# One product of six tiles instead of two of three ahead of the recurrent scans, on eight cores

## The diff under test

One w product now makes the terms of all six tiles of a state column (6,144 columns). The buffer `wb` has room for eight tiles: the product of an even column goes to places 0 to 5, that of an odd column to places 2 to 7. The columns are walked in alternate orders (tiles 2, 3, 4, 5, 0, 1 in an even one, 0 to 5 in an odd one), so that the last two tiles of a column lie outside the places of the next product, which is issued ahead of the column's last scan (J % 6 == 5). The locked background moves to slots with J % 3 == 2. GpSimd waits for the w product once in six tiles; in the other slot for locked work it waits, where there is such work, for the last operation of it (table `AFTER`). To make room, `kdb` is dropped: the tap matrices lie in the f32 arena `fa`, and in the ends of `dtr` and `hb` for the first two time slices. The buffers of the softplus (`SA`, `SR`) go from two to four deep.

```diff
-    wb = sbt("wb", [128, 2 * 3 * TN], BF16)
+    wb = sbt("wb", [128, 8 * TN], BF16)
...
-    kdb = sbt("kdb", [128, 2 * 512])
...
+    def kd_(u, o, k):
+        if u < 2:
+            return sl(hb, KH + k * 128, 128) if o % 2 else sl(
+                dtr, KD + k * 128, 128)
+        return FA(KF + (o % 2) * 512 + k * 128, 128)
+
+    def tile_of(J):
+        j = J % NT
+        return j if (J // NT) % 2 else (j + 2) % NT
...
-            q.wait_ge(s["w"], 2 * (dd - 2))
+            q.wait_ge(s["w"], dd - 2)
...
-            sa, sr = FA(SA + (i % 2) * 512), FA(SR + (i % 2) * 512)
+            sa, sr = FA(SA + (i % 4) * 512), FA(SR + (i % 4) * 512)
...
-            if n >= 2:
-                a.wait_ge(s["dt"], n - 1)
+            if n >= 4:
+                a.wait_ge(s["dt"], n - 3)
...
     def a_exp(a, J):
-        dd, ti = J // NT, J % NT
-        if ti == 0:
+        dd, ti = J // NT, tile_of(J)
+        if J % NT == 0:
...
-    def v_w(v, G):
-        c, g = G // 128, G % 128
-        dd, t3 = G // 2, (g % 2) * 3
-        if g == 0:
+    def v_w(v, dd):
+        c, p = dd // DH, dd % 2
+        if dd % DH == 0:
             front_done(v, 2 * c + 2)
-        if g % 2 == 0:
-            v.wait_ge(s["rdu%d" % (dd % 3)], 16 * (dd // 3 + 1))
-        if G >= 2:
-            v.wait_ge(s["scan"], 3 * (G - 1))
+        v.wait_ge(s["rdu%d" % (dd % 3)], 16 * (dd // 3 + 1))
+        if dd:
+            v.wait_ge(s["scan"], 6 * dd - 2)
         v.tensor_tensor(
-            out=sl(wb, (g % 2) * 3072, 3072).rearrange("p (a b) -> p a b", a=3),
-            in0=AP(dur, (dd % 3) * TN, [[3 * TN, 128], [0, 3], [1, TN]]),
-            in1=sl(bcl, ((c % 2) * 12 + t3) * TN, 3072).rearrange(
-                "p (a b) -> p a b", a=3),
+            out=sl(wb, 2 * p * TN, NT * TN).rearrange("p (a b) -> p a b", a=NT),
+            in0=AP(dur, (dd % 3) * TN, [[3 * TN, 128], [0, NT], [1, TN]]),
+            in1=sl(bcl, (c % 2) * 12 * TN, NT * TN).rearrange(
+                "p (a b) -> p a b", a=NT),
             op=ALU.mult).then_inc(s["w"], 1)
...
         v_w(v, 0)
         for J in range(NT_ALL):
-            v_advance(bg, min(J + 2, NT_ALL - 1), J % 3 == 1)
-            if J % 3 == 1 and J // 3 + 1 < NT_ALL // 3:
-                v_w(v, J // 3 + 1)
+            v_advance(bg, min(J + 2, NT_ALL - 1), J % 3 == 2)
+            if J % NT == NT - 1 and J // NT + 1 < NC * DH:
+                v_w(v, J // NT + 1)
             v_scan(v, J)
...
+    AFTER = {}
+    for ph, _ in PLAN:
+        u = ph[1]
+        if ph[0] == "P":
+            kept = [(3 * o + 5, "wq", 6 * o + 6) for o in range(8)]
+        elif ph[0] == "F":
+            kept = [(FD + 2 * j, "du", 8 * u + j + 1) for j in range(8)]
+        elif ph[0] == "O":
+            kept = [(DN + 7 * k // 2 + 8, "og", 2 * (8 * u + k) + 2)
+                    for k in range(8)] + [(DN + 36, "o_add", 8 * u + 8)]
+        else:
+            kept = []
+        for due, name, n in kept:
+            J = START[ph] + due - 2
+            AFTER[J + (2 - J) % 3] = (name, n)
+
     def g_m(g, J):
-        c, k, ti = J // NJ, J // 3, J % NT
+        c, k, ti = J // NJ, J // NT, tile_of(J)
         g.wait_ge(s["scan"], J + 1)
-        if J % 3 == 0 and k + 1 < NT_ALL // 3:
+        if J % NT == NT - 2 and k + 1 < NC * DH:
             g.wait_ge(s["w"], k + 2)
+        elif J + 1 in AFTER:
+            name, n = AFTER[J + 1]
+            g.wait_ge(s[name], n)
```

More of the change, by code:

```diff
@@ L140, in build @@
     X_, VN, QF, VT = 0, 2048, 3072, 4096
-    SA, SR, DTS, XH = 0, 1024, 2048, 4096
+    SA, SR, DTS, XH = 0, 8224, 2048, 4096
+    KF, KD, KH = 11264, 2064, 2496
     VW = 516
@@ L717, in sync_program @@
             q.wait_ge(s["o_st%d" % i], 64 * NS)
-    MD, DN = 30, 74
+    MD, DN, FD = 30, 74, 77
     TP = 1498 - START[("T", 0)]
@@ L841, in t_rest @@
                 ins = t.matmul(out=bank(q),
-                               lhsT=sl(kdb, (o % 2) * 512 + k * 128, 128),
+                               lhsT=kd_(u, o, k),
                                rhs=vt_rhs(u, o, k), start=(k == 0),
@@ L1271, in taps @@
             for k in range(4):
-                a.activation(out=sl(kdb, (o % 2) * 512 + k * 128, 128),
+                a.activation(out=kd_(u, o, k),
                              in_=idf.ap(), func=AF.Copy,
@@ L1322, in a_rest @@
                     a.wait_ge(s["m"], NJ * (c - 1))
-                    a.wait_ge(s["w"], 128 * (c - 1))
+                    a.wait_ge(s["w"], DH * (c - 1))
                 a.activation(out=sl(bcl, ((c % 2) * 12 + i) * TN + o0, TS),
@@ L1632, in v_rest @@
             n = 8 * u + j
-            yield 77 + 2 * j, True
+            yield FD + 2 * j, True
             v.wait_ge(s["sp"], 3 * n + 3)
@@ L1640, in v_rest @@
             v.tensor_tensor(out=FA(DTS + (j % 4) * 512),
-                            in0=FA(SA + (j % 2) * 512),
-                            in1=FA(SR + (j % 2) * 512), op=ALU.add
+                            in0=FA(SA + (j % 4) * 512),
+                            in1=FA(SR + (j % 4) * 512), op=ALU.add
                             ).then_inc(s["dt"], 1)
@@ L1787, in v_tail @@
         v_tail_sum(v, 15)
-    def v_w(v, G):
-        c, g = G // 128, G % 128
-        dd, t3 = G // 2, (g % 2) * 3
-        if g == 0:
+    def v_w(v, dd):
+        c, p = dd // DH, dd % 2
+        if dd % DH == 0:
             front_done(v, 2 * c + 2)
-        if g % 2 == 0:
-            v.wait_ge(s["rdu%d" % (dd % 3)], 16 * (dd // 3 + 1))
-        if G >= 2:
-            v.wait_ge(s["scan"], 3 * (G - 1))
+        v.wait_ge(s["rdu%d" % (dd % 3)], 16 * (dd // 3 + 1))
+        if dd:
+            v.wait_ge(s["scan"], 6 * dd - 2)
         v.tensor_tensor(
-            out=sl(wb, (g % 2) * 3072, 3072).rearrange("p (a b) -> p a b", a=3),
-            in0=AP(dur, (dd % 3) * TN, [[3 * TN, 128], [0, 3], [1, TN]]),
-            in1=sl(bcl, ((c % 2) * 12 + t3) * TN, 3072).rearrange(
-                "p (a b) -> p a b", a=3),
+            out=sl(wb, 2 * p * TN, NT * TN).rearrange("p (a b) -> p a b", a=NT),
+            in0=AP(dur, (dd % 3) * TN, [[3 * TN, 128], [0, NT], [1, TN]]),
+            in1=sl(bcl, (c % 2) * 12 * TN, NT * TN).rearrange(
+                "p (a b) -> p a b", a=NT),
             op=ALU.mult).then_inc(s["w"], 1)
     def v_scan(v, J):
-        c, j = J // NJ, J % NJ
-        g = j // 3
+        c, j, dd = J // NJ, J % NJ, J // NT
         v.wait_ge(s["exp"], J + 1)
-        if j % 3 == 0:
-            v.wait_ge(s["w"], c * 128 + g + 1)
+        if J % NT == 0:
+            v.wait_ge(s["w"], dd + 1)
         if J >= 3:
@@ L1817, in v_scan @@
             out=sl(hb, (J % 3) * TN, TN), data0=sl(pa, (J % 2) * TN, TN),
-            data1=sl(wb, (g % 2) * 3072 + (j % 3) * TN, TN),
+            data1=sl(wb, (2 * (dd % 2) + tile_of(J)) * TN, TN),
             initial=sl(cy, j, 1) if c % 2 else 0.0,
```

## The computation

```python
uc = lax.conv_general_dilated(ut, dw_kernel, (1,), [(k - 1, 0)], feature_group_count=d, ...)
...
dt = jax.nn.softplus(jnp.einsum('blhr,dr->blhd', dt_x, dt_proj_w) + dt_proj_b)
A = -jnp.exp(A_log)
def step(h, inp):
    dt_t, b_t, c_t, u_t = inp
    a_bar = jnp.exp(dt_t[..., None] * A[None, :, None, :])
    h = a_bar * h + (dt_t * u_t)[..., None] * b_t[:, :, None, :]
    y_t = jnp.einsum('bhds,bhs->bhd', h, c_t)
    return (h, y_t)
```

## The kernel as it stood

| | |
|---|---|
| time, median of 3 runs | 5388.42 us (5386.73 to 5409.18) |
| the profiled execution | 5347.29 us, span 5345.8 us |
| VectorE (DVE) busy | 4864.4 us, 91% of the span, 2,946 instructions |
| ScalarE (ACT) busy | 2799.3 us, 52% |
| GpSimd (POOL) busy | 3311.8 us, 62% |
| TensorE (PE) busy | 3135.7 us, 59% |
| spans of the eight cores | 5330.0 to 5345.8 us |

### One profiled run, no edit

The page is one execution under the profiler, slowest core; times in us unless marked ns, Lnnn a source line. Parts: engine busy times, 40 slices in busy tenths (PEclk is TensorE's granted clock), DMA queues, the critical chain, the costliest instruction groups (busy, mean ns, idle before and its releaser), DMA issues.

```text
span 5345.8 us, 52008 instructions; the slowest of 8 cores (5330.0 to 5345.8 us)
## 1 busy us (share of the span) xinstructions
PE 3135.7 (59%) x10800; PEld 1174.7 (22%) x10800; DVE 4864.4 (91%) x2946; ACT 2799.3 (52%) x4248; POOL 3311.8 (62%) x1600
## 2 busy tenths in 40 slices
PE   4923655633554756557547466575665656655479
PEld 2300211200211222222113122221222222211234
DVE  4199899999999999999999999999999999999954
ACT  4636667645766644444477665444444444444431
POOL 2057667677767666666676766666666666667720
PEclk9955676855675978778759587786877877877679
DMA  8533555522342543444325244444344344433314
GB/s 150 149 100 94 99 134 89 148 53 66 78 123 68 134 105 97 117 110 105 103 68 130 77 99 122 110 109 113 104 110 112 99 121 103 105 114 96 94 59 144
DMA packets 268581, 562.77 MB, mean 105 GB/s; under 512 B 26864, under 2 KB 92272, under 8 KB 267440
## 3 DMA queue, kind: packets, MB, share of 16 engines
q1 hardware_dynamic: 266608, 539.50, 38.8%
q0 software_dynamic: 1664, 19.93, 2.7%
HBM read 495.62 MB, written 103.56 MB: 112 GB/s over the span
## 4 chain that ended last, share of the span: by engine, by line
DVE 47%; issue 22%; PE 13%; ACT 11%; DMA 5%; DVEq 1%; POOL 1%; SPq 1%; ACTq 0%; POOLq 0%
DVE hb L1816 37%; DVE wb L1798 6%; ACT pa L1477 5%; PE pg L841 4%; DMA fa<-g_xn 2%; DMA fa<-xT 1%; PE pg L867 1%; ACT cy L1482 1%; PE pa L1011 1%; PE py L1018 1%; PE pg L887 1%; DVE ba L1674 1%; PE pg L854 1%; PE pg L186 1%; PE pg L916 1%
## 5 line engine op out<-in xcount | busy, mean ns | idle before, releaser
L1890 POOL TENSOR_TENSOR mb<-hb,bcl 128x1024 bf16<-128x1024 f32 x1536 | 3268.9, 2129 | 1804.5 <-DVE wb L1798 1498.0
L1477 ACT ACTIVATE pa<-dtr,cols 128x1024 f32<-128x1024 f32 x1536 | 1716.5, 1118 | 1945.0 <-DVE hb L1816 1938.4
L1061 PE MATMUL py<-mb,sel 128*128 128x512 bf16 x3072 | 1165.3, 485 | 1509.2 <-POOL mb L1890 1418.9
L1816 DVE TENSOR_TENSOR_SCAN hb<-pa,cy,wb 128x1024 f32<-128x1024 f32 x768 | 1760.8, 2330 | 48.4 <-ACT pa L1477 44.1
L1816 DVE TENSOR_TENSOR_SCAN hb<-pa,wb 128x1024 f32<-128x1024 f32 x768 | 1709.8, 2268 | 62.9 <-ACT cy L1482 61.1
L1798 DVE TENSOR_TENSOR wb<-dur,bcl 128x3072 bf16<-128x3072 bf16 x512 | 938.9, 1834 | 13.5 <-DMA dur<-g_du 13.2
L1061 PEld LDWEIGHTS py<-mb,sel 128*128 128x128 bf16 x3072 | 262.3, 103 | 2334.0 <-issue 2194.9
L916 PE MATMUL pg<-ba,wst 128*128 128x512 bf16 x1536 | 439.2, 442 | 258.9 <-DVE fa L1667 180.0
L867 PE MATMUL pg<-ba,wst 128*128 128x512 bf16 x1280 | 331.5, 409 | 107.2 <-ACT fa L1341 98.1
L916 PEld LDWEIGHTS pg<-ba,wst 128*128 128x128 bf16 x1536 | 159.5, 109 | 532.0 <-issue 423.4
L929 PE MATMUL pg<-ba,wst 128*128 128x512 bf16 x768 | 219.8, 451 | 46.5 <-ACT fa L1386 46.4
(11 more groups left out here) (179 smaller groups left out, 2596.7 us busy)
## 6 DMA issues: line engine op xcount, KB each, us to landing
dtr<-g_dt SPq DMA_DIRECT2D x256, 512.0 KB
dur<-g_du SPq DMA_DIRECT2D x256, 256.0 KB
wst<-g_gu SPq DMA_DIRECT2D x112, 512.0 KB, 4.0
wst<-g_dn SPq DMA_DIRECT2D x56, 512.0 KB, 8.3
wst<-g_bcw SPq DMA_DIRECT2D x96, 256.0 KB, 3.7
fa<-x SPq DMA_DIRECT2D x32, 512.0 KB, 4.9
g_xn<-fa SPq DMA_DIRECT2D x32, 512.0 KB, 4.4
wst<-g_pw SPq DMA_DIRECT2D x64, 256.0 KB, 4.9
```

Source lines behind the costliest of these rows:

```text
L1061: i = t.matmul(out=sl(py, hf * 512, 512), lhsT=sl(sel, d8 * 128, 128), rhs=sl(mb, (J % 4) * TN + hf * 512, 512), start=first, stop=last, s ...
L1477: a.activation(out=sl(pa, (J % 2) * TN, TN), in_=sl(dtr, (dd % 3) * TN, TN), func=AF.Exp, scale=col(C_A + ti)).then_inc(s["exp"], 1)
L1816: v.tensor_tensor_scan(out=sl(hb, (J % 3) * TN, TN), data0=sl(pa, (J % 2) * TN, TN), data1=sl(wb, (g % 2) * 3072 + (j % 3) * TN, TN), init ...
L1890: g.tensor_tensor(out=sl(mb, (J % 4) * TN, TN), in0=sl(hb, (J % 3) * TN, TN), in1=sl(bcl, ((c % 2) * 12 + 6 + ti) * TN, TN), op=ALU.mult). ...
```

## Measured

Faster: a run takes 1.0% less time than it did.

The time is 5337.14 us, median of 4 runs (5325.73 to 5353.64), against 5388.11 us before (5386.73 to 5409.18): ratio 0.9897, 95% interval 0.9862 to 0.9932, a gain of 51 us.

A forecast was written before the change was run, and what follows sets the result against it. The prediction took VectorE to bound the kernel from the first scan to the last w product. It summed 5388 - 49 (removed instructions) + 15 (waits for ScalarE) = 5354 us, range 5332 to 5392.

The forecast's parts named there:

- VectorE bounds the kernel: From first scan to last w product, VectorE hardly waits before a w product; scans, products and background follow in its queue.
- what one removed instruction gives back: VectorE's w products: 1.77 us to the next scan less 1.58 us for columns, 0.19 us; 256 removed give 49 us.
- the fixed part of 0.15 us: VectorE: an operation of one column takes 0.154 us; subtracted from a product's 1.73 us to leave 1.58 us for columns.
- ScalarE loses slack: ScalarE, two exponentials ahead, catches up less with six scans in a row; VectorE's 107 us of waits grow by 15 us.
- The way to a slower time: Six scans in a row double VectorE's waits for ScalarE, adding 107 us: 5446 us; chance of slower 0.09.
- GpSimd has room for the longer pause: GpSimd's pause at the w product grows to some 3.4 us once in six tiles, which it has room for.
- the deeper softplus buffers do nothing on the path: Softplus buffers made deeper: claimed to change nothing on the path.
- The place of the tap matrices: Tap matrices moved: claimed to change nothing on the path.
- The net of 34 us: Whole kernel: 49 us won from removed product instructions against 15 us more of VectorE's waits for ScalarE.

## Looking back

### Why the prediction was right, and which term was too large

The kernel got faster because VectorE, which sets its time, needs less time for the same products. On the slowest cores it was busy 4864.4 us before and 4826.8 us after, 37.6 us less; in the median of the eight cores it was 42.0 us less. Scans and background took what they had taken. Idle time took back 15.7 us on the slowest cores. The core span, the median span of a core, fell from 5335.7 to 5304.1 us, 31.6 us. The forecast was 49 us won, 15 us lost, 34 us net, on a time of 5388 us.

**That VectorE bounds the kernel was right.** With the six-tile product cut into two instructions it was busy 17.6 us more than in the changed kernel, and the core span was 15.2 us longer. With GpSimd never held it was busy 226 us more, and the profiled span was 214 us longer.

**The term that was mis-sized is what one removed instruction gives back.** The prediction took 0.19 us: the 1.77 us from a product's start to the next scan, less 1.58 us for its columns. Measured it is 37.4 us / 256 = 0.146 us on the slowest cores. The prediction called all of it time that does not grow with the columns. It is two things. Of the 0.19 us, 0.12 us is that the product it read was stretched by GpSimd's multiply (1.85 instead of 1.73 us). The other 0.07 us is the fixed part of 0.15 us less the 0.08 us by which a record overlaps the next. The second was right: 256 x 0.07 = 18 us, and 17.6 us were measured. The first was too large: 256 x 0.12 = 31 us against 20.0 us measured, 24.4 us in the median of the cores. It was counted for each of the 256 removed products, but the products with a scan in front of them, which alone meet the multiply in most cases, fell by 159, from 329 to 170.

**The main cause is two effects of about equal size, which the prediction had added up as one.** They are fewer products that start against GpSimd's running multiply, and 256 instructions fewer with the fixed time of each. With the six-tile product cut into two instructions in the same slot, VectorE was busy 4844.4 us and the core span was 5319.3 us. So 20.0 us of busy time are won without removing any instruction, and 17.6 us (15.2 us of span) by the merging. The merging saves 0.07 us per instruction: behind background it is 3.34 us from the start of the pair to the scan and 3.27 us from the start of the one product.

The first half is contention with GpSimd. A product right behind a scan often starts while GpSimd's multiply still runs, and its record is longer by what the multiply has left, less 0.11 us. Before the change 223 products met the last 0.15 to 0.25 us of a multiply and lost 0.09 us each, 20 us in sum. Another 44 met 0.25 to 1.8 us and lost 31 us in sum; in the longest such case GpSimd had waited 1.24 us for TensorE and started late. After the change it was 112 products (9 us) and 34 products (17 us). Of these 25 us some 4 are given back, since a product right behind a scan that meets no multiply is 0.02 us shorter than one behind another operation, and there are now fewer of them. With GpSimd held one tile earlier no product met a multiply, and all 256 took 3.33 to 3.36 us, which shows the multiply to be the cause.

How the two engines meet was seen with GpSimd's holds left out. A product that had started first kept its 3.33 us and the multiply beside it took 5.03 instead of 2.13 us; background operations of 0.68 us took 2.61 us where the multiply was first. The Trainium skill, SBUF — State Buffer, "SBUF: two separate sides", says that VectorE and GpSimd have one pair of ports in common; if a VectorE operation has two inputs in SBUF and GpSimd's reads SBUF too, the first to start keeps the pair for its whole instruction, and the other waits. This case's trace agrees: 5.03 us is near 2.13 us plus the 3.05 us that the product had left, 5.18 us.

For the other half, the Trainium skill, VectorE: DVE Perf Modes, "The TRN2 errata", says that an operation on SBUF pays a fixed latency between instructions, so that one large tile pays it once. This case's trace agrees that a removed instruction gives back a fixed time, 0.07 us here; 256 of them make 18 us, beside the 17.6 us of busy time.

**That ScalarE loses slack was right in direction, and the size lies in what was measured.** VectorE's waits for it rose from 106.8 to 124.0 us on the slowest cores, 17 us, where 15 were forecast. In the median of the cores they were 101.4 us before, and 118.8 and 107.5 us in two executions after, the second on cores 0 to 3 (spans 5293.2 to 5310.9 us). So the added wait is 6 to 17 us, and before was profiled only once. With the cut product, which keeps the six scans in a row, they were 108.8 us, also above before, so the added wait does not need the single instruction. That the row of six scans makes it, and not another part of the new order, was not tried by itself. The way to a slower time, a doubling of these waits to 5446 us, did not come about.

**That GpSimd has room for the longer pause was right, but with little to spare.** VectorE waited some 2 us in all for its multiplies. With GpSimd held for one more tile these waits were 54.5 us, its late multiplies met the locked background (1.36 instead of 0.73 us for one operation), and the kernel took 5465.31 us, ratio 1.0145 to the kernel before.

**That the deeper softplus buffers do nothing on the path was right as far as could be seen.** With two buffers again the core span was 30.4 us below that of the kernel before, on another chip, against 31.6 us with four. That ScalarE waits less for the sum (0.6 instead of 6.4 us) does not show in the time. The place of the tap matrices was not tried by itself.

**The net of 34 us came near the 32 us of the core span in part by luck.** The gain was forecast 7 to 11 us too large, and the loss can be up to 9 us smaller than forecast. The median time of the slowest core fell by more, by 46 to 51 us; the 14 to 19 us beyond the core span are not explained by the forecast's sum, and no run shows where they come from.

### What to carry to other kernels

Price a merged instruction by the distance between starts, at two sizes of the same operation and behind the neighbour that it will have: the shortest records of the two sizes gave 0.04 us here, and 0.07 us were measured. Where only records are at hand, take the overlap off, which was 20.5 us of 57.9. Look separately at what the removed instruction collides with at its start, as that can be worth as much as the instruction, and count how many of the removed ones meet it. Where VectorE and GpSimd take turns, a hold has to end in time for GpSimd to catch up: one tile more of it turned a gain of 32 us into a loss of 89 us (core span 5424.3 against 5335.7 us).

### What the runs showed of the hardware

- A w product that starts while GpSimd's multiply runs is longer by what the multiply has left, less about 0.11 us: 0.2 us left cost 0.09 us, 1.78 us left cost 1.67 us.
- The scans were not slowed by GpSimd's multiplies, which run beside nearly all of them: their means are 2268 and 2330 ns in the changed kernel and 2267 and 2328 ns without holds. The scans read `pa` from PSUM. Two-input operations between SBUF tiles were slowed: 0.68 us became 2.61 us. The operation that starts second pays for all.
- Without holds the product's record grew less than expected (mean 3.73 us, from 3.44 us), and GpSimd's multiply grew from 2,127 to 2,454 ns in the mean.
